# A recommendation model's interaction network in fp32: five more tile groups split into high and low parts, by VectorE with their products in PSUM, and all row numbers added in the prologue

## What was changed

Five groups (three in layer 1, two in layer 2) get a third mode, "V": VectorE writes the product z to PSUM (z_psum, two banks, one group at a time), ScalarE copies it to z_hi as for "G", and VectorE, not GpSimd, subtracts to get z_lo, two groups later in its own order (LAG = 2). TensorE treats the group as any split one. Together with a new placement of the modes, 14 of 24 groups are split (9 "G", 5 "V") in place of 9. The ring of z in SBUF goes from 8 to 7, and slots are given to "F" and "G" groups only; waits for a free slot are worked out by table. GpSimd adds the row numbers of chunk 0, then those of all other chunks in one instruction in the prologue, where it added ten at a time before each chunk's gathers, with a drain behind. The tower's accumulators move to other PSUM banks.

```diff
@@ -67,16 +67,14 @@
 GATHERS_AT = {14: GATHERS}
-RING = 8
+RING = 7
 SPLIT_RING = 5
-MODES1 = "FGFGFGFGFF"
+LAG = 2
+MODES1 = "FGVGFGVGGV"
 MODES0 = "FFFF"
-MODES2 = "FFGFGFGFGG"
+MODES2 = "FFFVFGGVGG"
 GROUPS1 = [(1, j, 2, m) for j, m in zip(range(0, TILES, 2), MODES1)]
 GROUPS0 = [(0, j, min(2, TILES0 - j), m) for j, m in zip(range(0, TILES0, 2), MODES0)]
 ORDER2 = [(DOUBLE + j) % TILES for j in range(0, TILES, 2)]
@@ -115,47 +113,42 @@
     return START[g - N1] if run == PROLOGUE else GROUPS[g]
-def slot(g, run=None):
-    return len(earlier(g, run)) % RING
-def splits(groups=GROUPS):
-    return sum(m == "G" for *_, m in groups)
+def of_mode(modes, groups=GROUPS):
+    return sum(m in modes for *_, m in groups)
+def slots_of(modes, ring):
+    groups = [g for g in range(len(GROUPS)) if GROUPS[g][3] in modes]
+    rounds = -(-len(groups) // ring)
+    short = rounds * ring - len(groups)
+    assert short <= rounds
+    order = [q for r in range(rounds) for q in range(ring - (r >= rounds - short))]
+    return dict(zip(groups, order))
+Z_SLOT = slots_of("FG", RING)
+SPLIT_SLOT = slots_of("GV", SPLIT_RING)
+def last_use(table, i, g, run=None):
+    if run == PROLOGUE:
+        return None
+    for b in range(g - 1, -1, -1):
+        if b in table and not (run == FINAL and b in LAYER0) and table[b] == table[g]:
+            return i * len(GROUPS) + len(earlier(b, run)) + 1
+    first = isinstance(i, int) and i == 0
+    for b in range(len(GROUPS) - 1, -1, -1):
+        if b in table and table[b] == table[g]:
+            if not first:
+                return i * len(GROUPS) + (len(earlier(b)) + 1 - len(GROUPS))
+            if b in LAYER0 and table is Z_SLOT:
+                return len(earlier(b, PROLOGUE)) + 1
 TOWER_PARTS = [(0, BATCH - ROWS), (BATCH - ROWS, BATCH)]
-SPLITS = splits()
-ROUNDS = -(-SPLITS // SPLIT_RING)
-SHORT_ROUNDS = ROUNDS * SPLIT_RING - SPLITS
-assert SHORT_ROUNDS <= ROUNDS
-SPLIT_SLOTS = [q for r in range(ROUNDS) for q in range(SPLIT_RING - (r >= ROUNDS - SHORT_ROUNDS))]
-def split_slot(g):
-    return SPLIT_SLOTS[splits(GROUPS[:g])]
-def last_use(i, g, run=None):
-    here = split_slot(g)
-    for b in range(g - 1, -1, -1):
-        if GROUPS[b][3] != "F" and not (run == FINAL and b in LAYER0) and split_slot(b) == here:
-            return len(earlier(b, run)) + 1
-    if isinstance(i, int) and i == 0:
-        return None
-    for b in range(len(GROUPS) - 1, -1, -1):
-        if GROUPS[b][3] != "F" and split_slot(b) == here:
-            return len(earlier(b)) + 1 - len(GROUPS)
...
@@ -192,7 +185,7 @@
         ids_sb = sb("ids_sb", [128, CHUNKS * GATHERS], I32)
         bases_sb = sb("bases_sb", [128, GATHERS], I32)
-        rows_now = sb("rows_now", [128, GATHERS], I32)
+        rows = sb("rows", [128, CHUNKS, GATHERS], I32)
         gathered_x = sb("gathered_x", [128, GATHERS, DIM])
@@ -233,17 +226,17 @@
         y_sb = sb("y_sb", [1, BATCH])
         acc = {0: ps("acc0"), 1: ps("acc1"), 2: ps("acc2")}
-        top_acc0, top_acc1 = ps("top_acc0"), ps("top_acc1")
-        y_acc = acc[0][0:1, :]
+        z_psum = ctx.enter_context(nc.psum_tensor("z_psum", [128, 2, COLS], F32))
         x_same = ps("x_same")
         h1 = ps("h1")
         h2 = ps("h2")
+        y_acc = h1[0:1, :]
         def top_acc(part, m):
-            banks = (top_acc0, top_acc1, acc[1], x_same) if part else (top_acc0, top_acc1)
+            banks = (z_psum[:, 0, :], z_psum[:, 1, :], acc[1], x_same) if part else (acc[0], x_same)
             return banks[m % len(banks)]
...
@@ -386,70 +380,70 @@
         @block.gpsimd
         def _(pool):
-            def find_rows(c):
-                nc.gpsimd.tensor_tensor(rows_now[:, :], ids_sb[:, bass.ds(c * GATHERS, GATHERS)],
-                                        bases_sb[:, :], ALU.add)
+            def find_rows(c0, c1):
+                at = slice(c0 * GATHERS, c1 * GATHERS)
+                nc.gpsimd.tensor_tensor(rows[:, c0:c1, :], ids_sb[:, at].rearrange("p (c g) -> p c g", g=GATHERS),
+                                        bases_sb[:, :].unsqueeze(1).broadcast_to([128, c1 - c0, GATHERS]), ALU.add)
                 pool.drain()
-            def gather(g):
+            def gather(c, g):
                 n = 128 if g < GATHERS - 1 else LAST
                 nc.gpsimd.indirect_dma_start(
                     gathered_x[0:n, g, :], None, table,
-                    bass.IndirectOffsetOnAxis(ap=rows_now[0:n, g:g + 1], axis=0)).then_inc(x_gathered[gathered_in(g)], 16)
+                    bass.IndirectOffsetOnAxis(ap=rows[0:n, c, g:g + 1], axis=0)).then_inc(x_gathered[gathered_in(g)], 16)
             def low(i, g, run=None):
                 layer, _, n, _ = GROUPS[g]
-                s, q = slot(g, run), split_slot(g)
+                s, q = Z_SLOT[g], SPLIT_SLOT[g]
                 k = GROUP_ROWS[layer]
-                pool.wait_ge(z_hi_ready, split_made(i, g, run))
+                pool.wait_ge(z_hi_ready, split_made(i, g, "GV", run))
                 nc.gpsimd.tensor_tensor(z_lo[0:k, q, 0:n, :], z[0:k, s, 0:n, :],
                                         z_hi[0:k, q, 0:n, :].bitcast(F32), ALU.subtract)\
-                    .then_inc(z_lo_ready, 1)
+                    .then_inc(z_lo_by_gpsimd, 1)
             mine = [g for g in range(len(GROUPS)) if GROUPS[g][3] == "G"]
             pool.wait_ge(ids_loaded, 32)
-            find_rows(0)
+            find_rows(0, 1)
             for g in range(GATHERS):
-                gather(g)
+                gather(0, g)
+            find_rows(1, CHUNKS)
             pool.wait_ge(scratch_written, WRITES)
-            find_rows(1)
             for g in range(GATHERS):
-                gather(g)
-            with pool.Fori(0, CHUNKS - 2) as i:
+                gather(1, g)
+            for i in range(CHUNKS):
                 done = 0
                 for g in range(len(GROUPS)):
-                    if g in GATHERS_AT:
+                    if i < CHUNKS - 2 and g in GATHERS_AT:
                         if not done:
-                            pool.wait_ge(scratch_written, i * WRITES + 2 * WRITES)
-                            find_rows(i + 2)
+                            pool.wait_ge(scratch_written, (i + 2) * WRITES)
                         for n in range(done, done + GATHERS_AT[g]):
-                            gather(n)
+                            gather(i + 2, n)
                         done += GATHERS_AT[g]
-                    if g in mine:
-                        low(i, g)
-            for g in mine:
-                low(CHUNKS - 2, g)
-            for g in mine:
-                if g not in LAYER0:
-                    low(CHUNKS - 1, g, FINAL)
+                    if g in mine and not (i == CHUNKS - 1 and g in LAYER0):
+                        low(i, g, FINAL if i == CHUNKS - 1 else None)
         @block.vector
         def _(dve):
             def product(c, g, run=None):
                 layer, j, n, m = group_of(g, run)
                 i = c.n
-                s = slot(g, run)
                 k = GROUP_ROWS[layer]
-                if not (isinstance(i, int) and made(i, g, run) <= RING):
-                    dve.wait_ge(z_used, made(i, g, run) - RING)
+                if m != "V" or run == PROLOGUE:
+                    used = last_use(Z_SLOT, i, g, run)
+                    if used is not None:
+                        dve.wait_ge(z_used, used)
+                else:
+                    lows = of_mode("V", earlier(g, run))
+                    if not (isinstance(i, int) and i == 0 and lows == 0):
+                        dve.wait_ge(z_lo_by_vector, i * of_mode("V") + lows)
+                to = z_psum[0:k, 0:n, :] if m == "V" else z[0:k, Z_SLOT[g], 0:n, :]
                 if layer == 0:
                     of = c if run == PROLOGUE else c.after(1)
                     if j == 0:
@@ -469,8 +463,19 @@
                         dve.wait_ge({1: h1_ready, 2: h2_ready}[layer], i * 2 + 2)
                     at, h = j + (BUFFER[c.parity] if j < DOUBLE else 0), {1: h1, 2: h2}[layer][:, :]
                 in0 = x_tiles[0:k, at:at + n, :]
-                nc.vector.tensor_tensor(z[0:k, s, 0:n, :], in0, h.unsqueeze(1).broadcast_to([k, n, COLS]),
+                nc.vector.tensor_tensor(to, in0, h.unsqueeze(1).broadcast_to([k, n, COLS]),
                                         ALU.mult).then_inc(z_ready, 1)
+            def low(i, g, run=None):
+                layer, _, n, m = GROUPS[g]
+                if m != "V":
+                    return
+                q = SPLIT_SLOT[g]
+                k = GROUP_ROWS[layer]
+                dve.wait_ge(z_hi_ready, split_made(i, g, "GV", run))
+                nc.vector.tensor_tensor(z_lo[0:k, q, 0:n, :], z_psum[0:k, 0:n, :],
+                                        z_hi[0:k, q, 0:n, :].bitcast(F32), ALU.subtract)\
+                    .then_inc(z_lo_by_vector, 1)
             def pool01(i):
@@ -488,14 +493,24 @@
             def iteration(c, run=None, first=False):
```

(41 more changed lines are left out.)

## The program it belongs to

```python
def _L0_rec_ref(x, W0, W1, W2, b0, b1, b2):          # x: 512 x 39 x 16
    h, outs = x, []
    for i, S in enumerate([128, 128, 128]):
        Fk = h.shape[1]                               # 39, 64, 64
        Wr = Ws[i].reshape(39, Fk, S)
        out = relu(einsum('bfd,bgd,fgs->bsd', x, h, Wr) + bs[i][None, :, None])
        if i != 2:
            h, direct = (out[:, :S // 2], out[:, S // 2:])
        else:
            direct = out
        outs.append(direct)
    return sum(concatenate(outs, axis=1), axis=-1)    # 512 x 256

def reference(dense_ctx, ids, tbl_0, ..., W_top1, b_top1, W_top2, b_top2, W_top3, ...):
    e = stack([tbl_0[ids[:, 0]], ..., tbl_38[ids[:, 38]]], axis=1)
    h = concatenate([_L0_rec_ref(e, ...), dense_ctx], axis=1)
    h = maximum(h @ W_top1 + b_top1, 0.0)
    h = maximum(h @ W_top2 + b_top2, 0.0)
    return h @ W_top3
```

## Where the time went without the edit

| | before |
|---|---|
| median of 3 runs | 675.09 us (674.06 to 675.12) |
| the profiled execution | 672.91 us, span 671.1 us |
| granted TensorE clock, mean of the span | 0.989 |
| TensorE busy | 627.0 us (93%), 1848 matmuls |
| VectorE busy | 461.0 us (69%) |
| ScalarE busy | 244.1 us (36%) |
| GpSimd busy | 493.3 us (74%) |
| DMA | 99.18 MB, mean 148 GB/s |
| chain that ended last, by engine | PE 88%, issue 6%, POOL 5% |
| of it, the group matmuls of line 677 | 84% |

### Its profile

The page is one execution under the profiler, slowest core; times in us unless marked ns, Lnnn a source line. Parts: engine busy times, 40 slices in busy tenths (PEclk is TensorE's granted clock), DMA queues, the critical chain, the costliest instruction groups (busy, mean ns, idle before and its releaser), DMA issues.

```text
span 671.1 us, 7079 instructions
## 1 busy us (share of the span) xinstructions
PE 627.0 (93%) x1848; PEld 348.5 (52%) x1848; DVE 461.0 (69%) x432; ACT 244.1 (36%) x298; POOL 493.3 (74%) x324
## 2 busy tenths in 40 slices
PE   0078999999999999999999999999999999999998
PEld 0025464656555564646555565646465555656346
DVE  2255786959595976869594968778595949686510
ACT  1121432515251524426152515334261525252231
POOL 6434897969788887879697888888796979557042
PEclk9988999999999999999999999999999999999998
DMA  7674553626364555536264646446262646450000
GB/s 256 174 222 140 191 163 121 193 79 194 121 209 142 195 156 179 168 87 210 83 207 125 209 142 195 156 167 180 91 201 75 202 142 210 139 188 0 0 1 0
DMA packets 76807, 99.18 MB, mean 148 GB/s; under 512 B 28117, under 2 KB 31317, under 8 KB 76544
## 3 DMA queue, kind: packets, MB, share of 16 engines
q1 hardware_dynamic: 69378, 93.30, 42.7%
q10 hardware_dynamic: 2302, 4.52, 2.0%
q0 software_dynamic: 5120, 1.29, 1.9%
HBM read 97.80 MB, written 5.47 MB: 154 GB/s over the span
## 4 chain that ended last, share of the span: by engine, by line
PE 88%; issue 6%; POOL 5%; POOLq 0%; ACT 0%; DVE 0%
PE acc L677 84%; POOL gathered_x L399 4%; PE top_acc L719 1%; POOL z_lo L408 1%; PE top_acc L696 1%; PE top_acc L699 1%; PE top_acc L695 1%; POOLq L394 0%; PE acc L724 0%; ACT x_tiles L588 0%; DVE y_sb L527 0%; PE x_same L695 0%; PE acc L695 0%; PE acc L696 0%; PE x_same L696 0%
## 5 line engine op out<-in xcount | busy, mean ns | idle before, releaser
L677 PE MATMUL acc<-z,w_raw 128*128 128x512 f32 (+1 forms) x928 | 423.9, 597 | 35.4 <-DVE z L472 35.4
L472 DVE TENSOR_TENSOR z<-x_tiles,h 128x1024 f32<-128x1024 f32 x320 | 369.5, 1218 | 122.1 <-ACT h L555 99.8
L408 POOL TENSOR_TENSOR z_lo<-z,z_hi 128x1024 fp32r<-128x1024 f32 x144 | 339.1, 2389 | 87.3 <-ACT z_hi L541 87.2
L677 PEld LDWEIGHTS acc<-z,w_raw 128*128 128x128 f32 (+1 forms) x928 | 177.4, 191 | 210.6 <-issue 191.8
L541 ACT ACTIVATE z_hi<-z 128x1024 fp32r<-128x1024 f32 x144 | 152.2, 1058 | 141.9 <-DVE z L472 138.9
L399 POOL DMA_INDIRECT gathered_x<-table_dram,rows_now x160 | 151.3, 946 | 69.1 <-issue 69.1
L677 PE MATMUL acc<-z_hi,w_lo 128*128 128x512 f32 x288 | 164.9, 572 | 5.1 <-POOL z_lo L408 5.1
L677 PE MATMUL acc<-z_lo,w_hi 128*128 128x512 f32 x288 | 115.3, 401 | 0.0
L555 ACT ACTIVATE h<-acc,bias 64x512 f32<-64x512 f32 x64 | 41.4, 647 | 196.2 <-PE acc L677 195.3
L472 DVE TENSOR_TENSOR z<-x_tiles,x_same 117x1024 f32<-117x1024 f32 x64 | 67.1, 1085 | 55.8 <-DMA x_tiles<-x_scratch 39.1
L677 PE MATMUL acc<-z_hi,w_hi 128*128 128x512 f32 x256 | 102.1, 399 | 0.0
(11 more groups left out here) (38 smaller groups left out, 44.9 us busy)
## 6 DMA issues: line engine op xcount, KB each, us to landing
x_tiles<-x_scratch SPq DMA_DIRECT2D x64, 512.0 KB, 5.1
x_tiles<-x_scratch SPq DMA_DIRECT2D x32, 1024.0 KB, 5.3
x_tiles<-x_scratch SPq DMA_DIRECT2D x16, 768.0 KB, 7.8
x_tiles<-x_scratch SPq DMA_DIRECT2D x32, 128.0 KB, 6.8
x_scratch<-x_scratch SPq DMA_DIRECT2D x16, 234.0 KB
x_same_in<-x_scratch SPq DMA_DIRECT2D x48, 78.0 KB
gathered_x<-table_dram,rows_now POOLq DMA_INDIRECT x160, 2.3
w_raw<-w_dram ACTq DMA_DIRECT2D x2, 1280.0 KB, 7.7
```

The costliest lines, as they stand in the source:

```text
L408: nc.gpsimd.tensor_tensor(z_lo[0:k, q, 0:n, :], z[0:k, s, 0:n, :], z_hi[0:k, q, 0:n, :].bitcast(F32), ALU.subtract)\
L472: nc.vector.tensor_tensor(z[0:k, s, 0:n, :], in0, h.unsqueeze(1).broadcast_to([k, n, COLS]), ALU.mult).then_inc(z_ready, 1)
L677: final = nc.tensor.matmul(acc[layer][:, :], w, of, start=(first and t == j and u == 0), stop=(last and t == j + n - 1 and u == len(parts) ...
```

## Forecast, written ahead of the run

The prediction took TensorE, without idle time in the steady chunks, to bound the kernel. From 675 us it took 26 us for 16 chunks and added 3 us for hand-overs: 652 us, range 646 to 663.

## Timing with the edit

Faster: a run takes 2.8% less time than it did.

The kernel after took 656.31 us (median of 4 runs, 654.95 to 657.53) against 675.11 us before (674.06 to 676.72, 4 runs of the same session). The ratio is 0.9718, with a 95% interval of 0.9700 to 0.9737: faster by 18.8 us, where 23 us were forecast. The profiled execution of after took 654.95 us, with a span of 652.8 us.

The account below looks back on a forecast made before the run.

Parts of the forecast that it names:

- TensorE sets the time, and splitting saves it steps: Steady chunks: TensorE has no idle time; moving ten tiles from raw to split cuts 37.1 to 35.4 us, 1.6 us less.
- VectorE can carry five more subtractions: VectorE in a steady chunk: five subtractions at 1.15 us each, 28.3 + 5.8 = 34.1 us, 1.3 us under the new period.
- comparison of sums: Each engine's work per chunk set against the new period: TensorE 35.4, VectorE 34.1, GpSimd 33.7 us; ScalarE near 20 us.
- The chain through one z in PSUM does not stall VectorE: Product, copy, subtraction in the five new groups: VectorE was counted at 34.1 us a chunk, with no stall added.
- strongest rival: Single z in PSUM stalls VectorE 0.7 us at each of five groups: 37.6 us a chunk, about 683 us; slower had 0.05.
- The row numbers let the splits through: GpSimd per chunk: 33.7 us without row addition and its 1.6 us gap, 35.5 with them, so removal lets the splits through.
- What is lost at the hand-overs: Layer ends (bias and relu, product, copy, subtraction) can leave TensorE waiting: 0.2 us a chunk, 3 us in all.
- All 16 chunks gain alike: All five groups are in layers 1 and 2, so every chunk gains: 16 x 1.6 = 26 us.
- the added splitting of weights: In the prologue, ahead of a wait for chunk 0's tiles: costs nothing.

## Afterwards

### Why the prediction was right in direction and size, and where it missed

**TensorE sets the time, and splitting saves it steps: right.** The prediction counted a raw tile as two steps of 0.43 us, a split tile as three of 0.23 us, and took 1.6 us off a chunk for the ten tiles that change mode. The old chunk's period, from one relu of h2 to the next, is 37.04 us, as its steps make it. The measured outcome, 656.3 us for 675.1, has this as its main cause: TensorE's steps fell from 37.0 to 35.4 us a chunk, and the period from 37.04 to 35.84 us. With the splits alone, and the row numbers as before, the kernel took 657.8 us (ratio 0.9734, interval 0.9718 to 0.9750), and with the row numbers alone, moved to the prologue of the old kernel, 675.6 us (0.9993, interval 0.9981 to 1.0005). The Trainium skill, in "FP8 and Floating Point Precision" under "TensorE Precision Notes", has true fp32 take four passes through the array. The trace agrees in its proportions: a raw tile costs 0.86 us, and one split step over the same 512 columns 0.233 us, so that three passes replace about four (3.7).

**VectorE can carry five more subtractions: right.** Each was taken at a product's 1.15 us. The instructions measured 1221 ns each, against 1216 ns for a product (both overlap the next one by some 0.08 us); a product written to PSUM took 1225 ns. VectorE was busy 32.8 of 35 us and still found 2.1 us a chunk to wait for h2. The prediction's comparison of sums left out, however, that 24.4 us of this work lie one behind another on the path that sets the new period (below). The Trainium skill, in "VectorE: DVE Perf Modes" under "The perf-mode tier table (the rule you actually need)", has an fp32 tensor_tensor at 1×, one element a cycle, in SBUF as well as with an operand in PSUM. That the product cost the same with z in PSUM as in SBUF (1225 and 1216 ns) agrees with that.

**The chain through one z in PSUM does not stall VectorE: right for the steady chunks.** The prediction's strongest rival was 0.7 us of stall at each of the five groups, and 683 us. VectorE ran through 24 us of a chunk without a gap. Two groups of lag were enough for ScalarE's copy (1.02 us) to be there. Such a stall came in chunk 0 (6.4 us, where ScalarE's copy stood behind a copy that waited for a DMA) and in the last chunk, which has no work of a next chunk between (1.15 us at 602.28 us, and 12 us beside the tower, where TensorE did not wait for it).

**The row numbers let the splits through: wrong.** The prediction added GpSimd's work to 35.5 us a chunk with the ten row additions left in, and so held their removal necessary for a new period of 35.4 us. With the ten additions and their drain put back into the new kernel it took 657.8 us for 656.3, at a mean period of 35.97 us for 35.84, and the intervals of the two overlap. A sum of an engine's work that is just under the period need not move it: the 1.8 us come right after layer 1's last subtraction, and the later waits of GpSimd for ScalarE's copies take up most of the delay (0.30, 0.64 and 0.42 us in the kernel after, which shrink to 0, 0 and 0.20 us in the chunk looked at). In the old kernel, with the row numbers moved to the prologue, the freed 1.6 us only lengthened GpSimd's wait behind the gathers from 1.57 to 3.18 us.

**What is lost at the hand-overs: mis-sized.** The term was 0.2 us a chunk on top of TensorE's 35.4 us, so 35.6 us. The period is 35.8 us in most chunks and 35.84 on average, a loss of 0.4 us: TensorE waits 0.15 and 0.23 us for two of GpSimd's subtractions, at the same two places of each chunk. A ring over four engines sets the larger loss: end of layer 1 on TensorE, relu of h2, 24.4 us of VectorE, a copy that stood 0.9 us in ScalarE's queue, two subtractions on GpSimd, two groups on TensorE. In a run in which TensorE left out one of three steps for the tiles that VectorE splits, 2.3 us of its work in a chunk, the period fell by only 0.49 us, to 35.32; 0.47 us of that work are on the ring. With ScalarE's copy of x_same and its relu of layer 2 moved behind its copy of group 7 the period fell by 0.25 us, to 35.56, and the kernel took 649.0 us (ratio to the old kernel 0.9591, for 0.9718 without the move). The prediction had looked at each engine's sum (35.4, 34.1, 33.7 us) and asked whether any exceeded TensorE's; the path that set the time crosses four engines and holds only a part of each one's work.

**All 16 chunks gain alike: wrong for the first and the last.** The prediction multiplied by 16. It put the added splitting of weights ahead of chunk 0 at nothing, and that held: layer 0 of chunk 0 ended at 40.6 us, against 42.0 before. The 15 steady intervals gave 18.7 us and the rest -0.4 us: the spans differ by 18.3 us. Of the 4 us by which the forecast gain was too large, the hand-overs are about 2.3 us and these two ends about 1.8 us. Layer 1 of chunk 0 ended at 69.67 us, against 69.44 before, although three of its groups had become cheaper. It is held by the transfer of chunk 1's x_same. ScalarE in chunk 0, first before, then after:

```profile
58.88 0.60 ACT L552 ACTIVATE x_same<-x_same_in 117x512 f32<-117x512 f32 x1 [7.59 <-DMA x_same_in<-x_scratch]
59.42 1.04 ACT L541 ACTIVATE z_hi<-z 128x1024 fp32r<-128x1024 f32 x1
```

```profile
58.22 0.60 ACT L569 ACTIVATE x_same<-x_same_in 117x512 f32<-117x512 f32 x1 [7.13 <-DMA x_same_in<-x_scratch]
58.76 1.01 ACT L558 ACTIVATE z_hi<-z_psum 128x1024 fp32r<-128x1024 f32 x1
59.66 1.99 ACT L558 ACTIVATE z_hi<-z 128x1024 fp32r<-128x1024 f32 x2
62.38 1.02 ACT L558 ACTIVATE z_hi<-z_psum 128x1024 fp32r<-128x1024 f32 x1 [0.72 <-DVE z_psum L466]
```

Before, one split of layer 1 stood behind the copy that waits for the transfer; after, four do, with 24 of TensorE's split steps. Two further runs had the copy of x_same and the relu of layer 2 later in ScalarE's order. With nothing else changed layer 1 of chunk 0 ended 27.6 us after layer 0; with VectorE's last subtraction of layer 1 also put ahead of the products that need x_same it ended 24.5 us after it, of which 1.2 us are an earlier transfer in that trace. The totals, 649.0 and 645.9 us, cannot be told apart by their intervals. At the other end of the kernel, from the last relu of h2 on, the trace has 45.5 us, and 45.3 before. Layer 2 of the last chunk did become shorter there, by 0.2 us (15.3 for 15.6 us, from its first matmul to its relu). Behind it 16 small matmuls of the tower took 3.1 us for 2.6 us; over the seven traces they take 2.3 to 3.6 us, so the 0.5 us are within that scatter.

### What to carry to other kernels

When a change relieves the engine that sets the time, the next limit need not be the engine with the next highest sum of work. Follow one period from an event to the same event in the next round, through every engine that it crosses, and add the durations and the queue positions: here that ring was 35.8 us with no engine's sum above 35.5. With three engines busy for over 85% of the period, moving two short instructions in the order of the lightly used one (ScalarE, 55% busy) took 0.25 us off it, while the removal of 1.8 us of GpSimd's work from a stretch with slack took off 0.13 us.

### What the runs showed of the hardware beyond expectation

The busy column showed TensorE at 35.00 of 35.00 us in a chunk in which its weight loads waited twice, for 0.4 us in all. With one of three steps left out for the tiles that VectorE splits, TensorE has 33.1 us of steps in a period of 35.3 us, 2.2 us short of it; the column showed 33.63 of 35.00 us, 1.4 us short. Short waits are to be read from the weight loads, not from the matmuls' busy time.

Behind a long wait TensorE ran slower for a while. In chunk 0 of the kernel after it was idle for 5.8 us before 61.07 us; from 61.66 to 66.78 us its split steps started 0.43 us apart and from 67.14 us on 0.23 us apart, and the granted clock is 0.66 from 60 to 70 us, so that it ran at 1.2 in place of 2.4 GHz for part of them. The 24 split steps from 61.07 to 69.47 us took 8.4 us, where the steady pace gives 5.6 us.
